# A four-layer graph network: a row of eight ready words in place of one packed word in the build of the count matrix

**Trace summary.** One profiled execution on the slowest core, in us unless ns is written; L12 is line 12 of the kernel. 1 busy time (PEld: TensorE's weight loads), 2 busy tenths in 40 slices (PEclk: granted clock), 3 DMA queues, 4 the chain that ended last, 5 costly groups with the idle time before them and its releaser, 6 DMA issues.

```text
span 2561.7 us, 37992 instructions
## 1 busy us (share of the span) xinstructions
PE 1810.1 (71%) x10227; PEld 1448.6 (57%) x10227; DVE 1851.8 (72%) x5390; ACT 566.3 (22%) x1186; POOL 882.9 (34%) x886
## 2 busy tenths in 40 slices
PE   3677789999999998564343443158873877877777
PEld 2222249998998996353333333157763655655657
DVE  8888889997887843665555555785558777777775
ACT  1655530000000001110000000022223444544441
POOL 2000000000000000277777777250002777777770
PEclk9666679999999998755555555568876777787778
DMA  4333345534552553344444444234421222222220
GB/s 142 152 155 145 139 179 185 191 141 148 188 193 91 201 199 115 101 133 124 127 128 126 127 126 123 63 105 127 125 73 43 56 56 55 56 55 56 55 54 26
DMA packets 98720, 299.76 MB, mean 117 GB/s; under 512 B 21472, under 2 KB 48871, under 8 KB 86240
## 3 DMA queue, kind: packets, MB, share of 16 engines
q1 hardware_dynamic: 69566, 232.90, 26.8%
q0 software_dynamic: 27712, 63.56, 9.6%
q10 hardware_dynamic: 1250, 0.86, 0.1%
HBM read 220.27 MB, written 76.97 MB: 116 GB/s over the span
## 4 chain that ended last, share of the span: by engine, by line
PE 36%; POOL 30%; DVE 17%; issue 14%; ACT 1%; DMA 1%; POOLq 0%; DVEq 0%; SPq 0%; ACTq 0%
PE PS L1388 16%; POOL G L552 14%; POOL G L535 10%; PE PS L1353 6%; POOL SCR L535 6%; PE PS L1494 6%; DVE SCR L869 5%; DVE G L868 3%; PE PS L1342 2%; PE PS L1497 1%; PE PS L1543 1%; DVE RX L717 1%; DVE G L1134 1%; ACT HB L569 1%; DVE OH L857 0%
## 5 line engine op out<-in xcount | busy, mean ns | idle before, releaser
L535 POOL DMA_INDIRECT G<-table,src_idx x255 | 260.5, 1021 | 1081.8 <-DMA table<-RX 1004.4
L552 POOL DMA_INDIRECT G<-table,gather_idx x415 | 404.1, 974 | 372.7 <-DMA table<-RX 246.6
L1449 PE MATMUL PS<-RX,OH 128*128 x830 | 210.7, 439 | 308.4 <-DVE OH L1004 308.4
L1529 PE MATMUL PS<-SCR,OH 128*128 128x256 f32 x830 | 296.9, 526 | 119.5 <-DVE SCR L1244 119.3
L1449 PEld LDWEIGHTS PS<-RX,OH 128*128 128x128 f32 x830 | 187.0, 328 | 335.3 <-issue 334.7
L1529 PEld LDWEIGHTS PS<-SCR,OH 128*128 128x128 f32 x830 | 211.4, 264 | 177.3 <-DVE SCR L1244 134.8
L1388 PE MATMUL PS<-HB,RX 128*128 128x132 f32 (+1 forms) x2500 | 297.0, 280 | 6.6 <-DVE HB L924 5.7
L1388 PEld LDWEIGHTS PS<-HB,RX 128*128 128x128 f32 x2500 | 289.2, 194 | 10.2 <-DVE HB L924 5.8
L1342 PE MATMUL PS<-SCR,G 128*128 128x400 bf16 x590 | 208.4, 477 | 73.8 <-DVE SCR L869 62.3
L1494 PE MATMUL PS<-G,OH 128*128 128x128 f32 x830 | 166.8, 358 | 47.0 <-issue 23.7
L1353 PE MATMUL PS<-HOT_R,GROUPED_R 128*119 128x448 f32 x830 | 188.8, 374 | 0.1
(11 more groups left out here) (310 smaller groups left out, 2752.7 us busy)
## 6 DMA issues: line engine op xcount, KB each, us to landing
RX<-adjacency SPq DMA_DIRECT2D x66, 1600.0 KB, 6.7
adjacency<-RX SPq DMA_DIRECT2D x25, 1600.0 KB, 5.2
RX<-gathered_rows SPq DMA_DIRECT2D x83, 320.0 KB, 3.0
gathered_rows<-G SPq DMA_DIRECT2D x51, 320.0 KB, 2.4
AT<-dst_in_block SPq DMA_DIRECT2D x83, 160.0 KB, 4.0
gathered_rows<-SCR SPq DMA_DIRECT2D x32, 320.0 KB, 2.4
G<-table,gather_idx POOLq DMA_INDIRECT x415, 2.5
G<-table,src_idx POOLq DMA_INDIRECT x255, 2.7
```

The lines of the kernel that those rows point to most:

```text
L535: pool.indirect_dma_start(score_rows(i)[:, q], None, tables[0], bass.IndirectOffsetOnAxis(ap=src_idx[:, v:v + 1], axis=0)).then_inc(s(f"sc ...
L552: pool.indirect_dma_start(G[:, p, q, :], None, tables[i], bass.IndirectOffsetOnAxis(ap=gather_idx[:, p, q:q + 1], axis=0)).then_inc(s(f"{n ...
L1449: ins = pe.matmul(view(PS, k % DEPTH * 1024 + 171 * q, [[1, XR_W]]), view(OH, (k % DEPTH * VB + q) * P, [[1, P]]), view(RX, b * XR_W, [[1, ...
L1529: ins = pe.matmul(PS[:, q, 0:MSG], OH[:, p, q, :], view(SCR, M_AT + (p * VB + q) * MSG, [[1, MSG]]), start=True, stop=True)
```

**Old kernel.**

| | before |
|---|---|
| time, median of 3 runs | 2562.12 us (2561.43 to 2562.75) |
| the profiled execution's own time | 2563.49 us |
| its span | 2561.7 us |
| granted TensorE clock, mean | 0.755 |
| PE busy | 1810.1 us (71%) |
| DVE busy | 1851.8 us (72%) |
| ACT busy | 566.3 us (22%) |

**Reference program.**

```python
deg = jnp.maximum(segment_sum(ones, dst, n), 1.0)
res = h; tmp = h
for i in range(3):
    tmp = tmp + segment_sum(tmp[src], dst, n) / deg[:, None]
    res = res + tmp / (1.0 + i)
```

**Patch.** In place of the packed word, VectorE writes for each group of seven visits a row of eight words: the seven offsets of the banks in PSUM, in elements (the bank times 512), and the number of subblocks that must have room. Two VectorE operations make all rows, in place of one shift and seven pairs of mask-and-shift and or. The rows lie in another buffer (`AT`). TensorE's sequencer loads the eight words by one instruction into eight registers and uses them as they are. The check of the loaded word's range becomes a check of the room count.

```diff
-        bank_words = RX[0:1, WORD_AT:WORD_AT + AB].bitcast(I32)
-        end_words = RX[0:1, WORD_AT + AB:WORD_AT + AB + SUBS // 2].bitcast(I32)
+        end_words = RX[0:1, WORD_AT:WORD_AT + SUBS // 2].bitcast(I32)
+        BANKS_AT = RAD * (NV + 1)
+        def bank_row(k):
+            return view(AT, BANKS_AT + 8 * k, [[1, 8]], 1).bitcast(I32)
...
-            done(dve.tensor_scalar(bank_words, view(HB, 1200 + AV - 1, [[AV, AB]], 1).bitcast(I32), ROOM_BIT, None, ALU.logical_shift_left))
-            for q in range(AV):
-                to = some
-                done(dve.tensor_scalar(to, view(HB, 1200 + q, [[AV, AB]], 1).bitcast(I32), BANKS - 1, 3 * q, ALU.bitwise_and, ALU.logical_shift_left))
-                done(dve.tensor_tensor(bank_words, bank_words, some, ALU.bitwise_or))
+            dve.tensor_scalar(view(AT, BANKS_AT + AV, [[8, AB]], 1).bitcast(I32), view(HB, 1200 + AV - 1, [[AV, AB]], 1).bitcast(I32), 1.0, None, ALU.add)
+            done(dve.tensor_scalar(view(AT, BANKS_AT, [[8, AB], [1, AV]], 1).bitcast(I32), view(HB, 1200, [[AV, AB], [1, AV]], 1).bitcast(I32),
+                                   BANKS - 1, 9, ALU.bitwise_and, ALU.logical_shift_left))
...
             for k in range(AB):
-                word = pe.value_load(bank_words[0:1, k:k + 1], min_val=0, max_val=(SUBS << ROOM_BIT) - 1)
-                pe.wait_ge(s("banks_zeroed"), (word >> ROOM_BIT) + 1)
+                _, at = nc.values_load_multi_w_load_instructions(bank_row(k), engines=[mybir.EngineType.PE])
+                pe.wait_ge(s("banks_zeroed"), nc.s_assert_within(at[AV], 1, SUBS))
                 for q in range(min(AV, NVA - AV * k)):
                     v = AV * k + q
                     pe.wait_ge(s("visit_hot"), v + 1)
-                    pe.matmul(PSF[:, bass.ds(((word >> (3 * q)) & (BANKS - 1)) << 9, KEYS)], src_hot(v), key_hot(v), start=False, stop=False,
+                    pe.matmul(PSF[:, bass.ds(at[q], KEYS)], src_hot(v), key_hot(v), start=False, stop=False,
                               skip_group_check=True).then_inc(s("visit_built"), 1)
```

More of the change, by code:

```diff
@@ L63 @@
 BANKS = 8
-ROOM_BIT = 3 * AV
 HOTS = 20
@@ L181, in gnn_program @@
         last_of_tile = HB[0:1, NT:2 * NT]
-        bank_words = RX[0:1, WORD_AT:WORD_AT + AB].bitcast(I32)
-        end_words = RX[0:1, WORD_AT + AB:WORD_AT + AB + SUBS // 2].bitcast(I32)
+        end_words = RX[0:1, WORD_AT:WORD_AT + SUBS // 2].bitcast(I32)
+        BANKS_AT = RAD * (NV + 1)
+        assert (BANKS_AT * 4) % 16 == 0 and BANKS_AT + 8 * AB <= ROWS * (NV + 1)
+        def bank_row(k):
+            return view(AT, BANKS_AT + 8 * k, [[1, 8]], 1).bitcast(I32)
         IDS_AT = NPAD + 340
@@ L788, in _ @@
             dve.wait_ge(s("merge_turned"), 1)
-            subs, some = HB[0:1, 1200:1200 + AB * AV].bitcast(I32), HB[0:1, 1800:1800 + AB].bitcast(I32)
+            subs = HB[0:1, 1200:1200 + AB * AV].bitcast(I32)
             dve.tensor_copy(subs[:, 0:4 * P], PS[0:1, 3, 0:4 * P])
```

**Forecast.** TensorE's instruction stream bounds the build: 0.2 to 0.4 us saved a group, times 85, gives 17 to 34 us; with about 3 us before and up to 3 us lost after, about 24 us less: 2538 us, 8 in 10 within 2515 to 2563.

**Outcome.** Run time went up by 2.8%.

| | before | after |
|---|---|---|
| time, median of 8 runs | 2564.03 us | 2634.39 us |
| ratio to before | | 1.0276 (95% interval 1.0265 to 1.0287) |
| span of the profiled execution | 2561.7 us | 2630.4 us |
| first mask of VectorE | 80.1 us | 76.2 us |
| first summation matmul (line 1388 before, 1390 after) | 362.8 us | 431.4 us |

The kernel became slower by 70 us. The last three rows place the loss, and they are differences of starts in the two traces. The shorter preparation gives back 3.9 us, and behind the build nothing changes. The build itself, from its first mask to the first summation matmul, went from 282.7 to 355.2 us: 72.5 us more, which less 3.9 and with 0.1 behind the build is the 68.7 us between the spans.

What follows compares the result with a forecast made beforehand.

Steps and rivals of the forecast that it cites:

- The bound of the stage: Count-matrix build, about 80 to 362 us: TensorE's instruction stream bounds it, VectorE close behind, idle 33.0 us before its first mask.
- What the change leaves per visit: Each of the build's 590 visits: the change takes out some register operations, perhaps 0.04 us a visit.
- The worth of the unpacking: Build's visits: some of 1095 register operations of 0.036 us go, perhaps 0.04 us a visit; with heads about 0.5 us a group.
- The unpacking at the head of a group: Head of each seven-visit group in the build: unpacking of 0.16 us and a shift of about 0.07 us go.
- The price of a boundary: Between groups in the build: weight loads 1.15 us apart, 0.83 us more than a visit, 70 us over 84 boundaries.
- The load of eight registers: Head of each group: one load now fills eight registers, estimated at 0.1 to 0.3 us more than 0.30 us.
- the strongest way to the other side: Group heads: load costs 0.30 us for each register, 2.1 us more a group against 0.5 saved; kernel about 2698 us.
- The cap by VectorE: Build: VectorE can win back only its 33.0 us idle, less where ScalarE's eviction holds TensorE up.
- The small terms: Around the build: about 3 us gained by fewer small VectorE operations before; up to 3 us from VectorE's add to X after.
- VectorE's add to X: After the build: so far hidden behind VectorE's lead of 20 visits, it may show up, up to 3 us.

**Why the prediction was wrong.**

With only these checks left out, the changed kernel took 2518.1 us against 2567.6 us before on the same chip, ratio 0.981 where with them it is 1.028: they cost 120 us, all of the loss and more. (At the 0.28 us a visit measured below, 590 checks would be 165 us; without them the build meets VectorE's pace first.)

**The bound of the stage: right.** The prediction said that TensorE's instruction stream sets the pace of the build and that VectorE is close behind. In the kernel before, one more short sequencer operation per visit, an assert, made the kernel 63 us longer, while the masks of a visit were ready 8.3 us (median) before its weight load. With half the columns in each matmul the changed kernel's build took 355.7 us against 355.2, so the matmul does not count there (in the kernel before this was not tried). With the checks out, VectorE's wait for TensorE fell from 95.8 us to nothing and the build ran at VectorE's pace.

**What the change leaves per visit: wrong, and this step failed.** The prediction said that the change takes register operations "out of each visit", about 0.04 us, and read the diff as if `at[q]` went straight into the address. In fact the changed kernel runs two more sequencer operations ahead of each matmul. Put alone into the kernel before, the assert (booked at 18 ns in the profile) moved the weight loads from 0.32 to 0.40 us apart, and with the comparison (booked at 151 ns) they stood 0.62 us apart: about 0.28 us a visit for both, 0.016 us of a longer address operation left out. After the change they stand 0.40 us apart, 0.08 us more than before. Over the 505 distances inside groups that is 39.4 us; the 84 group boundaries carry the other 32.9 us (mean 1.73 us against 1.34).

**The worth of the unpacking: far too small.** By difference, 0.28 us of added operations and 0.08 us of net loss leave about 0.20 us a visit for what was taken away, where the prediction had 0.04. The changed kernel without the checks agrees: in its bursts the weight loads stood as little as 0.115 us apart, 0.21 us less than in the kernel before. The prediction took the operations at their booked durations of 0.036 us and discounted even those, where all 1095 went. The two operations measured one by one cost about 0.05 to 0.06 us each beyond what the profile books. The Trainium skill, page "Perfetto Trace Analysis", section "Per-engine timelines", says of a sequencer-only instruction that the profiler reports its execution alone, and not the fetch and decode before it or the push behind it. The trace agrees that more passes than is booked: 18 ns booked, about 77 ns of distance gained.

**The unpacking at the head of a group: wrong.** The prediction took the fused operation of 0.16 us behind the load for unpacking and struck it out. It was the check of the loaded word's range, and the changed kernel has it still, on the room count, at 0.146 us. Only the shift of 0.07 us went. The price of a boundary came from one example of 1.15 us, near the shortest; over all 84 of the kernel before the mean is 1.34 us.

**The load of eight registers: a little too cheap.** The estimate was 0.1 to 0.3 us above 0.30 us. The median load took 0.591 against 0.303 us, the upper end. But in either kernel some 25 of the 85 loads, which begin while a block is stored to DRAM, take longer still, up to 0.93 us for one word and 1.80 us for eight, so the loads of the stage came to 71.2 against 39.8 us, 0.37 us more a group. In the kernel before, the wide load with rows on 16-byte boundaries cost 33 us by itself, of which 1.3 us are a later start of the build. That makes it the second part of the loss, most of the 32.9 us at the boundaries. The dearer load was also the strongest way to the other side that the prediction named, at 0.30 us a register. It came to 0.288 us for seven more registers, 0.041 us each. The kernel did end slower, mostly by another way. The Trainium skill, page "DMA: Bandwidth & Descriptors", section "Latency and other measured facts", gives a `tensor_load` a floor of about 600 ns; here one word took 303 ns and only eight took 591, so the measurement decides.

**The cap by VectorE: too low.** The prediction let VectorE win back at most its 33 us of idle time. Without the checks the build went from 282.7 to 237.6 us, 45 us. Three parts make up the 45. VectorE's idle time of 32.5 us at TensorE went. Another 6 us or so are lost overlap: while VectorE runs freely a narrow mask starts 0.08 us before the wide mask ahead of it ends, and each of its some 70 stops lost that as well (from the first narrow mask to the last VectorE took 272.3 us, without the checks 233.2 us, 39.1 us less). The last 6.0 us are TensorE's lag: before, the first summation matmul came 10.4 us after the start of the last narrow mask (352.4 to 362.8 us), without the checks 4.4 us (309.5 to 313.9 us).

**The small terms: right.** About 3 us were expected of the shorter preparation and 3.9 came (first mask at 76.2 against 80.1 us). The term varies: in all three traces with the new preparation the first mask came at 76.2 to 76.6 us, in the five with the old one at 79.2 to 81.7 us. The stages behind the build stayed the same, 2198.9 and 2199.0 us. VectorE's add to X, for which up to 3 us were set aside, stayed hidden in the changed kernel, as TensorE ended later still; with the checks out the first summation matmul waited 1.9 us for VectorE behind that add.

What is not separated is how much of the 32.9 us at the boundaries is waiting for banks: TensorE's waits for ScalarE's zeros grew from 9.0 to 27.2 us by the trace, but they overlap with the sequencer's own time, and the longer loads alone come to 31.5 us.

**What to carry to other kernels.**



**What the runs showed of the hardware.**

- An assert of the sequencer booked at 18 ns took about 77 ns of TensorE's stream; a three-part fused register operation booked at 151 ns took about 200 ns.
- A load of eight adjacent words into registers took 0.59 us where it began on a multiple of 16 bytes and 1.93 us, at times up to 4.6 us, elsewhere; one word took 0.30 us wherever it began. What makes the longest of them was not tried.
- Loads that began 0.6 to 4.1 us behind the issue of a block's store to DRAM took 0.53 to 0.93 us for one word in the kernel before, in place of 0.30; in the changed kernel, 0.7 to 4.4 us behind it, 0.64 to 1.80 us for eight, in place of 0.59. No load in that stretch was fast. That the store slows them is argued from this timing alone.
- Without the checks the sequencer passed seven visits in 1.00 us. The granted clock of TensorE in the build was 0.63 before (80 to 362 us), 0.50 after (76 to 431 us), which is the lower of its two levels (1.2 GHz) throughout, and 0.82 without the checks (76 to 314 us): in these three, the slower the visits, the lower the clock. The lower clock did not set the changed kernel's pace, as halving the matmuls at 0.50 changed nothing; that the pace set the clock is argued, not shown. VectorE's wide mask took 333 ns in the build without the checks, in place of 317.
